# Reordering the TensorE work at the head of each pipelined period, with one product moved to another PSUM bank

### Which function is being tuned?

```python
qn = layer_norm(Q); q, k, v = heads(qn @ Wq + bq), heads(KV @ Wk + bk), heads(KV @ Wv + bv)
ctx = softmax(q k^T / sqrt(16)) v
x = Q + (ctx @ Wo + bo)
x = x + silu(layer_norm(x) @ W1 + b1) @ W2 + b2        # W1: 256 x 1024
# the second layer: query = x, key = value = the context
Q_phi, K_phi = elu(query), elu(key)
KV = K_phi^T value
Z = 1 / (Q_phi . sum(K_phi) + 1e-6)
out = layer_norm(query + (Q_phi KV) * Z)
```

### What was edited?

The first half of the first up block goes ahead of the query columns. The key/value projection goes ahead of the mixed product. The linear attention goes behind the key columns and half of the second up block. The mixed product is written to bank 2 of S instead of bank 1 of X, so the query, key and x columns no longer wait until it has been split, and it waits instead for the probabilities of `b`. ScalarE reads the mixed product and makes the high part of the attended rows behind its copies of keys and values; VectorE makes the first hidden block ahead of the mixed product's low part.

```diff
--- before.py
+++ after.py
@@ -396,7 +396,6 @@
 
             def q_phi_columns(e, a):
                 pe.wait_ge(q_phi_set, done(e, QT))
-                wait(pe, mix_split, number(e))
                 if a is not None:
                     pe.wait_ge(q_split, done(a))
                 rows_to_columns(X[:, 1], q_phi).then_inc(qpT_ps, 1)
@@ -418,11 +417,15 @@
                 split_mm(X[0:LK, 3, 0:2 * D], lambda c, s: (cT_hi, cT_lo)[s][:, c],
                          lambda c, m: (wkv_hi, wkv_lo)[m][:, c], KD).then_inc(kv_rows_ps, 1)
 
-            def mixing(e):
+            def mixing(e, b):
 
                 pe.wait_ge(qpT_split, done(e))
                 pe.wait_ge(kp_split, done(e))
-                split_mm(X[0:LK, 1, LQ:2 * LQ], lambda c, s: (kp_hi, kp_lo)[s][:, c],
+                if b is not None:
+                    pe.wait_ge(probs_set, done(b, PAIRS))
+                else:
+                    pe.wait_ge(x3_set, number(e))
+                split_mm(S[0:LK, 2, 0:LQ], lambda c, s: (kp_hi, kp_lo)[s][:, c],
                          lambda c, m: (qpT_hi, qpT_lo)[m][:, c], KD).then_inc(mix_ps, 1)
 
             def last_mixing(e, t):
@@ -484,7 +487,7 @@
             def k_columns(f, a, e):
                 pe.wait_ge(k_copied, done(f))
                 if e is not None:
-                    pe.wait_ge(mix_split, done(e))
+                    pe.wait_ge(qpT_split, done(e))
                 elif a is not None:
                     pe.wait_ge(q_split, done(a))
                 for g in range(KD):
@@ -508,12 +511,10 @@
                 last = nc.tensor.transpose(S[0:H * QT, 0, 0:P], neg_max[:].rearrange("p h t -> p (h t)"), ident[:])
                 last.then_inc(maxT_ps, 1)
 
-            def x_columns(f, e):
+            def x_columns(f):
                 pe.wait_ge(xn_set, done(f))
                 if not is_first(f):
                     pe.wait_ge(k_split, done(f))
-                if e is not None:
-                    pe.wait_ge(mix_split, done(e))
                 rows_to_columns(X[:, 1], xn).then_inc(xT_ps, 1)
 
             def project_q(f):
@@ -595,7 +596,7 @@
                     up(1)
                     q_phi_columns(e, a)
                     up(2)
-                    mixing(e)
+                    mixing(e, b)
                     up(3)
                     linear_attention(e, b)
                     for u in range(NU):
@@ -613,24 +614,25 @@
                     context_columns(f, a, d, e)
                     if is_first(f):
                         query_tilt()
-                        x_columns(f, e)
+                        x_columns(f)
                         pe.wait_ge(proj_set, 1)
                 if f is None and e is not None:
                     up(0)
                     q_phi_columns(e, a)
                     up(1, [0])
-                    mixing(e)
+                    mixing(e, b)
                 elif f is not None:
+                    up(0, [0])
                     if e is not None:
                         q_phi_columns(e, a)
-                    up(0)
-                    if e is not None:
-                        mixing(e)
+                    up(0, [1])
                     project_kv(f, a, b)
                     if e is not None:
-                        linear_attention(e, b)
+                        mixing(e, b)
                     k_columns(f, a, e)
                     up(1, [0])
+                    if e is not None:
+                        linear_attention(e, b)
                 if a is not None:
                     if is_first(a):
                         pe.wait_ge(w1_set, 1)
@@ -776,7 +778,7 @@
                 def mixed_high():
                     act.wait_ge(mix_ps, done(e))
                     wait(act, la_ps, QT * number(e))
-                    nc.scalar.copy(mix_hi[:], X[0:LK, 1, LQ:2 * LQ]).then_inc(mix_hid, 1)
+                    nc.scalar.copy(mix_hi[:], S[0:LK, 2, 0:LQ]).then_inc(mix_hid, 1)
 
                 if e is not None:
                     if b is None:
@@ -807,9 +809,6 @@
 
                 if e is not None and not is_last(d):
                     gate(0)
-                    mixed_high()
-                if b is not None and e is not None:
-                    attended_high()
                 if f is not None:
                     if is_first(f):
                         normalise_x()
@@ -828,8 +827,9 @@
                     last.then_inc(v_copied, 1)
                 if is_last(d):
                     gate(2)
+                if e is not None:
                     mixed_high()
-                if b is not None and e is None:
+                if b is not None:
                     attended_high()
                 if e is None:
                     gate(0)
@@ -1182,16 +1182,16 @@
                 if is_last(d):
                     hidden(d, 2)
                     last_hidden_lo(d, 0)
+                if d is not None and not is_last(d):
+                    hidden(d, 0)
                 if e is not None:
                     dve.wait_ge(mix_hid, done(e))
-                    lo_part(mix_lo[:], X[0:LK, 1, LQ:2 * LQ], mix_hi[:]).then_inc(mix_split, 1)
+                    lo_part(mix_lo[:], S[0:LK, 2, 0:LQ], mix_hi[:]).then_inc(mix_split, 1)
                 if f is not None and b is not None:
                     keys_elu()
                 if is_last(d):
                     hidden(d, 3)
                     last_hidden_lo(d, 1)
-                if d is not None and not is_last(d):
-                    hidden(d, 0)
                 if e is not None:
                     division(e)
                 if is_last(d):
```

### What does the profiler show before the change?

One profiled execution on the slowest core, in us unless ns is written; L12 is line 12 of the kernel. 1 busy time (PEld: TensorE's weight loads), 2 busy tenths in 40 slices (PEclk: granted clock), 3 DMA queues, 4 the chain that ended last, 5 costly groups with the idle time before them and its releaser, 6 DMA issues.

```text
span 880.7 us, 20860 instructions
## 1 busy us (share of the span) xinstructions
PE 845.0 (96%) x7044; PEld 759.9 (86%) x7044; DVE 685.8 (78%) x1546; ACT 573.9 (65%) x1261; POOL 646.0 (73%) x1009
## 2 busy tenths in 40 slices
PE   7779999999999999999999999999999999998985
PEld 4558998999899899999899999989889999897884
DVE  4558877887888788787877877888778788887756
ACT  4526677767667766766677667766776676676541
POOL 9124587777777877777778777877877777777775
PEclk9669999999999999999999999999999999999997
DMA  8413334342333443323334342233343423333001
GB/s 226 87 40 61 65 74 84 74 84 67 67 67 74 79 84 74 78 66 64 77 70 84 73 85 71 64 67 76 76 85 73 84 66 70 66 74 62 16 1 37
DMA packets 57682, 63.64 MB, mean 72 GB/s; under 512 B 8036, under 2 KB 45030, under 8 KB 57575
## 3 DMA queue, kind: packets, MB, share of 16 engines
q1 hardware_dynamic: 56870, 61.51, 33.7%
q10 hardware_dynamic: 704, 0.79, 0.7%
HBM read 15.87 MB, written 8.39 MB: 28 GB/s over the span
## 4 chain that ended last, share of the span: by engine, by line
PE 90%; DVE 3%; DMA 2%; issue 1%; ACT 1%; SPq 1%; POOL 1%; POOLq 0%; ACTq 0%; DVEq 0%
PE X L463 20%; PE X L545 20%; PE X L335 18%; PE S L561 7%; PE X L577 7%; PE S L479 7%; PE X L377 4%; PE S L335 3%; PE S L377 2%; PE X L393 1%; DMA k_stack<-k_hi 1%; SPq L303 1%; PE X L491 1%; PE S L508 1%; DMA q_stack<-maxT_lo 1%
## 5 line engine op out<-in xcount | busy, mean ns | idle before, releaser
L1358 POOL TENSOR_TENSOR a_lo<-act_f,a_hi 128x512 fp32r<-128x512 f32 x124 | 160.3, 1293 | 21.4 <-ACT a_hi L727 17.8
L1004 DVE TENSOR_REDUCE neg_max<-S 128x8 f32<-128x960 f32 x128 | 143.9, 1148 | 38.6 <-PE S L479 38.6
L897 ACT ACTIVATE probs_all<-S 120x512 f32<-120x512 f32 x256 | 138.0, 600 | 38.3 <-PE S L561 34.6
L463 PE MATMUL X<-hT_lo,w_hi 128*128 128x256 f32 x512 | 152.4, 298 | 0.8 <-DVE S L1043 0.8
L545 PE MATMUL X<-w_lo,a_hi 128*128 128x256 f32 x512 | 149.7, 292 | 1.7 <-POOL a_lo L1358 1.6
L545 PE MATMUL X<-w_hi,a_lo 128*128 128x256 f32 x512 | 144.1, 281 | 0.0
L463 PE MATMUL X<-hT_hi,w_hi 128*128 128x256 f32 x512 | 143.9, 281 | 0.0
L545 PE MATMUL X<-w_hi,a_hi 128*128 128x256 f32 x512 | 143.6, 280 | 0.0
L463 PE MATMUL X<-hT_hi,w_lo 128*128 128x256 f32 x512 | 143.4, 280 | 0.0
L733 ACT ACTIVATE late<-X 128x512 f32<-128x512 f32 x128 | 75.8, 592 | 90.0 <-PE X L463 86.5
L1012 DVE SCALAR_TENSOR_TENSOR act_f<-late,X 128x512 f32<-128x512 f32 x128 | 87.1, 681 | 30.6 <-ACT late L733 30.3
(11 more groups left out here) (171 smaller groups left out, 2327.4 us busy)
## 6 DMA issues: line engine op xcount, KB each, us to landing
q_stack<-q_hi SPq DMA_DIRECT2D x62, 256.0 KB, 5.6
xs<-in_x_dram SPq DMA_DIRECT2D x32, 256.0 KB, 2.8
q_stack<-q_lo SPq DMA_DIRECT2D x31, 256.0 KB, 6.9
out_dram<-x_tiles SPq DMA_DIRECT2D x31, 256.0 KB, 2.2
k_stack<-k_hi SPq DMA_DIRECT2D x128, 60.0 KB, 2.5
cs<-in_ctx_dram SPq DMA_DIRECT2D x32, 120.0 KB, 2.2
k_stack<-k_lo SPq DMA_DIRECT2D x64, 60.0 KB, 2.5
act_f<-in_L_xattn_W_dram SPq DMA_DIRECT2D x1, 1024.0 KB, 5.1
```

The source lines that it names most:

```text
L463: last = nc.tensor.matmul(o, (w1_hi, w1_lo)[s][:, c, m * P:(m + 1) * P], (hT_hi, hT_lo)[v][:, c], start=(n == 0), stop=(n == len(parts) - 1))
L897: nc.scalar.activation(probs[:, 2 * p:2 * p + 2], S[0:LK, t_bank(p)].rearrange("k (h q) -> k h q", h=2), ACT.Exp).then_inc(probs_set, 1)
L1004: V.tensor_reduce(neg_max[:, :, t].rearrange("p (a m) -> p m a", a=2)[:, pairs], S[:].rearrange("p b n -> p (b n)").rearrange("p (m n) -> ...
L1358: G.tensor_tensor(a_lo[:, u], act_f[:, u], a_hi[:, u].bitcast(F32), ALU.subtract).then_inc(a_split, 1)
```

### What were the times without the change?

| | |
|---|---|
| median of 3 runs | 882.88 us |
| profiled execution, its own time | 882.51 us |
| its span | 880.7 us |
| PE, VectorE, ScalarE, GpSimd busy | 845.0, 685.8, 573.9, 646.0 us |
| PE's share of the chain that ended last | 90% |
| PE busy in 100 to 780 us, by six windows | 119.94, 119.93, 119.93, 119.93, 119.94 of 120.00; 79.95 of 80.00 |
| granted TensorE clock in those windows | 1.00 |

### Faster or slower?

Change in run time: +0.54%.

| | before | after |
|---|---|---|
| median, us | 882.88 | 887.92 (887.12 to 888.27) |
| ratio, 95% interval | | 1.0054 (1.0039 to 1.0068) |
| profiled execution, its own time, us | 882.51 | 888.07 |
| its span, us | 880.7 | 885.3 |
| median distance of the context columns from one period to the next, 27 periods, us | 25.34 | 25.45 |

The account below looks back on a forecast made before the run. PE was taken to bound the steady part: a 0.35 us gain per period, given back by new waits and late restarts, left 0.11 us lost in 28 periods, 3.1 us, so 886.0 us, 8 times in 10 between 879.5 and 890.5.

Parts of the forecast that it names:

- The gain: On PE, two short waits go and a third switch costs about 0.09 us: net 0.35 us in 28 periods, 9.8 us.
- a third switch from transposes to products: On PE, one more change from transposes to products, costing about 0.09 us.
- the wait ahead of the query columns: On PE behind the key columns: 0.21 us of waiting for the elu of the queries, to be covered.
- The chain behind the linear attention: Linear attention through reciprocal and scaling: about 2.2 us against 1.88 us of PE work, so PE waits some 0.3 us.
- The restarts: On PE: 0.1 us of late restart behind each wait.
- The linear attention's own wait: VectorE's low part of the mixed product comes out at about 455.8, when linear attention can start: a short wait.
- The sum: Whole kernel: gain and new waits together cost 0.11 us in 28 periods, 3.1 us, giving 886.0 us.
- slower by over 0.3%: Whole kernel: the outcome slower than before by over 0.3%, given a chance of 0.48.
- The forecast's other side: ScalarE, free when the reciprocal ends, scales sooner; PE keeps most of the 0.35 us, ending near 875 us.

### Why was the prediction right?

The change made the kernel slower, by 5.04 us (882.88 to 887.92 us, ratio 1.0054). The main cause is a new wait. The linear attention was put 1.04 us of PE work closer to the scores that overwrite its PSUM banks (1.88 us of work between the two starts instead of 2.92). The chain that has to end between them, the product itself, VectorE's reciprocal and ScalarE's scaling, took 2.3 us. PE waits 0.32 us in each period and restarts 0.10 us late. With the scalings cut from 0.84 to 0.47 us (32 of 256 columns scaled, the rest left out), and nothing else touched, the changed kernel took 876.09 us (ratio 0.9927 to the kernel before), while the same cut left the kernel before where it was (0.9996).

Point by point:

- **The gain.** The prediction took two waits away, 0.21 us ahead of the query columns and 0.23 ahead of the mixed product, and paid 0.09 for a third switch from transposes to products: 0.35 us. Both waits went. The net gain up to the linear attention is 0.41 us: the first half of the scores comes 6.16 us after the context columns instead of 6.46, and in this 6.16 lie 0.11 us lost at the linear attention. The gain was sized 0.06 too small. The term that was mis-sized is the wait ahead of the query columns: it costs on its far side too, as they had also run 0.06 to 0.07 us slower for having waited. With the query columns put back ahead of the whole first up block the period of the changed kernel grew by 0.21 us (0.23 ahead of the columns and 0.07 behind them, less 0.09 for the switch), not by the 0.12 that the prediction's terms give.
- **The chain behind the linear attention.** It was put at about 2.2 us against 1.88 us of PE work, a wait of some 0.3 us. Measured: 2.32 us (456.89 to 459.21), a wait of 0.32 us (the other 0.1 us is a late restart inside the linear attention, below). The reciprocal ended 1.40 us after the linear attention's start, not 1.29, as that product's own second matmul came 0.10 us late. In the kernel before the same chain took 2.47 us (455.10 to 457.57), 0.45 us short of the scores. ScalarE was still busy with the high part of the keys when the reciprocal ended at 456.39, and took up the scaling only at 456.73; after the change it stood idle for 0.90 us ahead of the scaling. So a slack of 0.45 us and a move of 1.04 us did not add up to 0.59 us of delay at the scores' second half. It was 0.44 us. ScalarE's row for the high part of the keys in the kernel before:

```profile
456.23 0.61 ACT L842 ACTIVATE k_hi<-X,cols 128x120 fp32r<-128x120 f32 x2 [0.22 <-PE X L491]
```

- **The restarts.** The prediction gave 0.1 us of late restart to each wait. It shows twice: 0.23 us between the first and second matmul of the linear attention, and 0.55 instead of 0.45 us from the scores to the output projection. In a running stream a weight load starts 0.11 us ahead of its matmul (459.65 and 459.76 for the output projection); behind the wait the load and the matmul of the scores start together at 459.21, and so they do at the linear attention, at 456.89. The wait is booked on the weight load (10.0 us in 27 waits), so behind it the load is not hidden. The Trainium skill, in "TensorE: Matmul & The Clock Gate", section "Step-by-step: what each phase is for", states that TensorE pulls a weight load ahead of matmuls in flight, so that the next weights load while the present matmul runs. The trace agrees for the stream without a wait, by the 0.11 us.
- **The linear attention's own wait.** It was expected to be short, and is: VectorE's low part ends at 456.84, PE would have been there at 456.88 and started at 456.89. Only the late restart is left of it. That it comes from this low part is read off the two times; the list of waits has no entry for it. In the variant with the linear attention ahead of half of the second up block, PE waited 0.83 us for this same low part.
- **The sum.** 0.11 us in 28 periods, 3.1 us, was forecast. The 27 periods whose ends can be compared took 684.40 and 687.56 us: 3.2 us, 0.12 each. Gain and loss were both sized too small, by 0.06 and some 0.07, so the difference held. That the two errors cancel is luck.
- **What the sum left out.** The measured 5.04 us is 1.9 more than 3.1. In the profiled executions the stretch after the last context columns is 1.9 us longer (102.6 and 100.8 us). Of this 0.1 us is the 28th period; about 0.4 us is VectorE making the low part of the mixed product behind the first hidden block, which PE awaits there; and about 1.4 us is one stretch, 818 to 821 us, at a granted clock of 0.52, about the lower of its two levels (1.2 GHz), in which the output projection took 2.57 us instead of 1.42. The stretch up to the fifth context columns is 0.4 us shorter. These parts make up the 4.6 us between the two spans (880.7 and 885.3 us); what is left up to the 5.04 us of the medians is open. So is whether the other executions of the changed kernel had the stretch at the lower clock. It does not belong to the new order as such: of five profiled kernels with the new order, the changed one and four variants of it, two had it (output projection 2.57 and 2.29 us) and three had not (1.37 to 1.42 us); of three with the old order none had it. The prediction's range (879.5 to 890.5) held the result; its chance of 0.48 for "slower by over 0.3%" was cautious for a mechanism that the rows already priced.

The forecast's other side, that ScalarE would finish soon enough and PE keep the gain, near 875 us, did not come, but it had the right price: with the scalings short the kernel took 876.09 us.

### What carries over to other kernels?

When a block of work is moved later on the bounding engine, add up the chain behind it (product, reciprocal, scaling, read-out) and the engine's own work that is left until the next block needs the same PSUM bank; here a slack of 0.45 us was used up by a move of 1.04 us. Look for waits of TensorE in the rows of its weight loads and in the distances between starts: in the kernel before PE was busy for 119.9 of each 120 us and still had two waits of 0.2 us in each period. Price a wait with its late restart, about 0.1 us here, and with the transposes behind it, which took 0.42 instead of 0.35 us. And before a hole is filled with work from further down, check the stretch from which it is taken: there a second chain can be just as long as the work, and no row of waits shows it: moving 0.70 us of PE work out of such a stretch made the kernel before 2.3% slower.

### What did the runs show that was not expected?

The kernel before stood exactly at the edge of a second chain. From the second half of the first scores to the transpose of the maxima PE works 6.85 us, and VectorE's unbroken chain from those scores through the last maxima takes 6.83 us, as measured where PE waits for it. The trace lists no wait there. With half of the third up block, 0.70 us of PE work, moved out of the stretch to a place ahead of those scores, the kernel before took 901.81 us (ratio 1.0229, 0.69 us a period more): all of it came back as a wait for the last maxima.

In the drain of the pipeline both kernels have a wait of 1.32 us ahead of the same scores. After it the granted clock of the profiled execution was 1.00 in the kernel before and 0.52 in the changed one for the next 3 us (818 to 821 us; averages of the windows). What PE did before differs little (one more wait, of 0.17 us, in the changed kernel): behind the same 1.32 us the clock fell in one and not in the other. It did not fall either in two variants of the changed kernel with the same wait of 1.32 us, one with the query columns put back and one with the linear attention ahead of half an up block; there the output projection took 1.42 and 1.41 us. What decides it is open.

```profile
816.00:819.00 3.00, 3.00 (x28) 3.00 (x27) 2.82 (x7) 0.63 (x2) 1.44 (x3) 1.00 0.02 5
```

```profile
818.00:821.00 3.00, 3.00 (x17) 3.00 (x16) 2.10 (x3) 0.07 (x1) 1.94 (x3) 0.52 0.03 5
```

The first row is a window of the kernel before, the second of the changed kernel; the columns are length, then busy us and instructions of PE, its weight loads, VectorE, ScalarE and GpSimd, then the granted clock, the DMA share and GB/s. PE is busy all the time in both, with 28 matmuls in one and 17 in the other.
